# Feature products of one sample a matmul in four column strips, and a new order of turns, lookups and MLP

**Trace summary.** How to read it: one execution, slowest core, us unless ns; L and a number is a source line. 1 busy time by engine, 2 the same in 40 slices (tenths; PEclk the granted TensorE clock), 3 DMA queues, 4 the chain that set the end, 5 groups by cost and what they waited for, 6 DMA issues and landing times.

```text
span 428.1 us, 9812 instructions
## 1 busy us (share of the span) xinstructions
PE 346.2 (81%) x4060; PEld 322.0 (75%) x4060; DVE 218.0 (51%) x446; ACT 160.5 (37%) x282; POOL 277.2 (65%) x284
## 2 busy tenths in 40 slices
PE   0557898759998899949997499966999699949637
PEld 0557897749997889849996499856899599949535
DVE  2567988552575447742575417744177525730210
ACT  2544155312454234412453035421245224532512
POOL 6777777777777777777777756777277775730000
PEclk9999899888999899978999599996999789988969
DMA  6995572573235824563346523465133741240030
GB/s 177 261 227 148 111 214 82 141 158 80 70 107 107 151 57 88 128 138 75 76 109 104 129 63 57 110 136 105 33 89 105 136 101 43 86 102 0 10 62 0
DMA packets 52867, 44.66 MB, mean 104 GB/s; under 512 B 33420, under 2 KB 44948, under 8 KB 52824
## 3 DMA queue, kind: packets, MB, share of 16 engines
q1 hardware_dynamic: 35880, 24.98, 27.8%
q0 software_dynamic: 8832, 18.11, 15.6%
q10 hardware_dynamic: 8112, 0.96, 1.5%
HBM read 38.04 MB, written 5.98 MB: 103 GB/s over the span
## 4 chain that ended last, share of the span: by engine, by line
PE 66%; DMA 12%; POOL 6%; DVE 5%; ACT 4%; issue 4%; ACTq 3%; SPq 0%; DVEq 0%
PE ps_hot L497 28%; PE ps_gram L517 11%; PE ps_mlp L542 11%; DMA pairs<-gram_scratch 8%; PE ps_mlp L548 7%; PE ps_turn L483 6%; POOL rows L460 6%; ACTq L332 3%; DMA rows<-in_tbl,idx 3%; PE ps_mlp L552 2%; ACT x_hi L571 2%; ACT x L571 2%; DVE x_lo L732 2%; DVE onehot L705 2%; DVE tab_lo L691 1%
## 5 line engine op out<-in xcount | busy, mean ns | idle before, releaser
L460 POOL DMA_INDIRECT rows<-in_tbl,idx x276 | 276.3, 1001 | 100.9 <-issue 80.5
L497 PE MATMUL ps_hot<-onehot,tab_hi 125*128 125x256 f32 x588 | 170.1, 319 | 37.5 <-DVE onehot L705 37.4
L705 DVE TENSOR_SCALAR onehot<-ids_b,row_no 125x512 fp32r<-125x512 int32 (+1 forms) x326 | 144.3, 477 | 95.4 <-PE ps_hot L497 93.5
L497 PE MATMUL ps_hot<-onehot,tab_lo 125*128 125x256 f32 x588 | 158.3, 299 | 0.0
L497 PEld LDWEIGHTS ps_hot<-onehot,tab_hi 125*128 125x128 f32 x588 | 121.6, 207 | 43.2 <-DVE onehot L705 38.9
L497 PEld LDWEIGHTS ps_hot<-onehot,tab_lo 125*128 125x128 f32 x588 | 122.3, 208 | 0.2
L517 PE MATMUL ps_gram<-x 128*54 128x54 f32 x2048 | 59.5, 215 | 7.4 <-ACT x L571 3.1
L483 PE MATMUL ps_turn<-ident,rows 128*128 128x128 f32 x292 | 47.2, 280 | 21.8 <-DMA rows<-in_tbl,idx 21.0
L517 PEld LDWEIGHTS ps_gram<-x 128*54 128x54 f32 x2048 | 55.3, 131 | 12.2 <-issue 3.8
L343 DVE COPY cells<-ps_gram 54x432 f32<-54x432 f32 x64 | 39.1, 611 | 48.4 <-PE ps_gram L517 43.6
L571 ACT ACTIVATE x<-ps_turn 128x512 f32<-128x512 f32 (+1 forms) x68 | 45.1, 666 | 39.2 <-PE ps_turn L483 39.0
(11 more groups left out here) (40 smaller groups left out, 128.1 us busy)
## 6 DMA issues: line engine op xcount, KB each, us to landing
ids_b<-in_ids_t SPq DMA_DIRECT2D x31, 256.0 KB, 6.2
gram_scratch<-cells SPq DMA_DIRECT2D x64, 91.1 KB
rows<-in_tbl,idx POOLq DMA_INDIRECT x276, 7.0
pairs<-gram_scratch SPq DMA_DIRECT2D x72, 26.0 KB
x<-in_tbl SPq DMA_DIRECT2D x3, 448.0 KB
ids_b<-in_ids_t SPq DMA_DIRECT2D x8, 128.0 KB, 4.0
rows<-in_r_dense_output SPq DMA_DIRECT2D x16, 64.0 KB
w<-in_tbl SPq DMA_DIRECT2D x2, 448.0 KB
```

Of the source, the lines that this page charges most:

```text
L460: pool.indirect_dma_start(rows[:, t % 2, row_slot[f], :], None, tables[f - 1], bass.IndirectOffsetOnAxis(ap=idx[:, t, f - 1:f], axis=0)).t ...
L497: last = nc.tensor.matmul(ps_hot[unit % 2][:, j, :], tab[0:VP, s, :], onehot[0:VP, n % OH_BUFS, j, :], start=(s == 0 and part == 0 and j = ...
L705: nc.vector.tensor_scalar(onehot[0:VP, n % OH_BUFS, 0:many, :], ids_b[0:VP, unit % IDS_BUFS, 0:many, :], row_no[UNIT_STEPS[u]][0:VP, s:s + ...
```

**Timings so far.**

| what | value |
|---|---|
| time, median of 3 runs | 430.2 us (423.87 to 436.17) |
| time of the profiled execution | 429.96 us |
| its span | 428.1 us |
| mean granted TensorE clock | 0.928 |
| TensorE matmul (PE) busy | 346.2 us (81%) |
| TensorE weight load (PEld) busy | 322.0 us (75%) |
| GpSimd (POOL) busy | 277.2 us (65%) |
| VectorE (DVE) busy | 218.0 us (51%) |
| ScalarE (ACT) busy | 160.5 us (37%) |
| DMA queues, share of 16 engines | 27.8% + 15.6% + 1.5% + 0.6% |

**Computes.**

```python
# B = 2048 samples, 26 tables of 1000 to 125000 rows, D = 128, all fp32
e = stack([tbl_n[ids[:, n]] for n in range(26)], axis=1)          # B, 26, 128
combined = concatenate([dense[:, None, :], e], axis=1)            # B, 27, 128
interactions = einsum('bfd,bgd->bfg', combined, combined)         # B, 27, 27
iu, ju = triu_indices(27, k=1)
z = concatenate([dense, interactions[:, iu, ju]], axis=1)         # B, 128 + 351
h = concatenate([z, dense], axis=1)                               # B, 607
h = maximum(h @ W_top1 + b_top1, 0)                               # 512
h = maximum(h @ W_top2 + b_top2, 0)                               # 256
y = h @ W_top3
```

**Patch.** Two things are changed together. The gram takes one sample a matmul (27x27) and puts it in one of four strips of 32 columns, so 128 matmuls a tile and not 64; a PSUM bank then holds 64 samples and not 32, a tile needs two copies of 123 partitions (one by ScalarE, one by VectorE) and not eight of 54, and the two banks are cleared once at the start, since the copies read the gaps between the strips too. In the plan, the split and the MLP of chunk c-1 stand behind the turns of the second tile of chunk c and behind 8 more hot steps, and the gram of that second tile stands behind the MLP; all of the pairs but the last chunk's are fetched from SyncE's queue. At the start, the loads of the tables and the order of their splits are moved, with a `passage` buffer of its own for one of them.

```diff
 
         return sum(len(units_of(n)) for n in range(c)) + u
 
-    TWO = 2 * F
-    GB = 8
+    GB = 16
     GBANKS = P // (4 * GB)
     FOURS = P // 4
-    HALF = P // 2
+    STRIP = P // 4
+    STRIPS = 3 * STRIP + F
     CELLS = F * F
     BLOCKS = 4 * TILES
     lines = pair_lines(F, KR)
...
         return [("mlp", c, 3, 0, k) for k in range(M2)]
 
     MLP_GROUPS = M1 + M2 + 1
-    EARLY, MORE = UNIT_STEPS[0], 12
-
-    def fetches(c):
-        return [("fetch", c, k) for k in range(KP)]
+    EARLY = UNIT_STEPS[0]
+
+
+    BEHIND, WITH_TURNS, AHEAD_OF_MLP, IN_MLP = 10, 4, 8, 4
 
     plan = []
-    for c in range(CHUNKS):
-        last = c == CHUNKS - 1
-
-        early = [] if last else hot_items(c + 1, 0, EARLY)
-        more = [] if last else hot_items(c + 1, EARLY, EARLY + MORE)
+    for c in range(CHUNKS - 1):
+        late, ahead = hot_items(c, -LATE_STEPS) if c else [], hot_items(c + 1, 0, -LATE_STEPS)
+
+        early, ahead = ahead[:EARLY + 1], ahead[EARLY + 1:]
         if c == 0:
-            plan += spread(turns(0), hot_items(0))
-            plan += grams(0) + [("low", 7)] + early + [("low", 8)] + more
+            first = hot_items(0)
+            plan += first[:6] + spread(turns(0), first[6:])
+            plan += grams(0) + [("low", 7)] + early + [("low", 8)]
         else:
-            plan += spread(turns(2 * c)[:-1], hot_items(c, -LATE_STEPS)) + turns(2 * c)[-1:]
-            plan += early[:4] + spread(grams(2 * c), fetches(c - 1)) + early[4:]
-            plan += [("split", c - 1)] + more[:9]
-            plan += mlp(c - 1, 1) + more[9:11] + mlp(c - 1, 2) + more[11:] + mlp(c - 1, 3)
-
-        fill = [] if last else hot_items(c + 1, EARLY + MORE, -LATE_STEPS)
-        plan += spread(turns(2 * c + 1), fill[:-4]) + fill[-4:]
-        plan += spread(grams(2 * c + 1), [] if c else [("w1", k) for k in slices])
-        plan += [] if last else [("dense_split", c)]
-    plan += fetches(CHUNKS - 1) + [("last_split", k) for k in slices]
-    plan += [("mlp", CHUNKS - 1, 1, m, k) for k in slices for m in range(M1)]
-    plan += mlp(CHUNKS - 1, 2) + mlp(CHUNKS - 1, 3)
+            plan += spread(turns(2 * c)[:-1], late) + turns(2 * c)[-1:] + early[:4] + grams(2 * c) + early[4:]
+        behind, ahead = ahead[:BEHIND], ahead[BEHIND:]
+        with_turns, ahead = ahead[:WITH_TURNS], ahead[WITH_TURNS:]
+        before_mlp, ahead = ahead[:AHEAD_OF_MLP], ahead[AHEAD_OF_MLP:]
+        in_mlp, ahead = ahead[:IN_MLP], ahead[IN_MLP:]
+        plan += behind + spread(turns(2 * c + 1), with_turns)
+        if c:
+            plan += [("split", c - 1)] + before_mlp
+            plan += mlp(c - 1, 1) + in_mlp[:2] + mlp(c - 1, 2) + in_mlp[2:] + mlp(c - 1, 3)
+        else:
+            plan += [("w1", k) for k in slices] + before_mlp + in_mlp
+        plan += ahead + grams(2 * c + 1) + [("dense_split", c)]
+
+
+    c = CHUNKS - 1
+    plan += spread(turns(2 * c)[:-1], hot_items(c, -LATE_STEPS)) + turns(2 * c)[-1:] + grams(2 * c)
+    plan += [("split", c - 1)] + mlp(c - 1, 1) + mlp(c - 1, 2) + mlp(c - 1, 3)
+    plan += turns(2 * c + 1) + grams(2 * c + 1)
+    plan += [("fetch", c, k) for k in range(KP)] + [("last_split", k) for k in slices]
+    plan += [("mlp", c, 1, m, k) for k in slices for m in range(M1)] + mlp(c, 2) + mlp(c, 3)
 
     def slice_rows(k):
         return P if k == KD else KR
...
         row_no_i = {n: sb(f"row_no_i{n}", [P, n], I32) for n in sizes}
         row_no = {n: sb(f"row_no{n}", [P, n], F32) for n in sizes}
         ident = sb("ident", [P, P], F32)
-        cells = sb("cells", [P, 2, TWO, FOURS], F32)
+        cells = sb("cells", [P, 2, F, FOURS], F32)
+        passage = sb("passage", [P, 10 * D], F32)
         pairs = sb("pairs", [P, KP, CHUNK], F32)
         x_hi = sb("x_hi", [P, KP + 1, CHUNK], F32R)
         x_lo = sb("x_lo", [P, KP + 1, CHUNK], F32R)
...
         y = sb("y", [1, CHUNK], F32)
 
 
-        half_cells = [cells[0:VP, n, :, :].rearrange("p c i -> p (c i)") for n in range(2)]
+        all_cells = cells[0:VP, :, :, :].rearrange("p n c i -> p (n c i)")
         spare = x[0:VP, SLOTS - 1, :, :].rearrange("p b f -> p (b f)")
         hidden_flat, w2_flat = (t[:].rearrange("p m n -> p (m n)") for t in (hidden, w2))
         stage = ([spare[:, n * 8 * D:(n + 1) * 8 * D] for n in range(3)]
-                 + half_cells + [hidden_flat[0:VP, :], w2_flat[0:VP, :]])
+                 + [all_cells, passage[0:VP, :], hidden_flat[0:VP, :], w2_flat[0:VP, :]])
 
         through = [(20, 5, 0), (12, 6, 0), (13, 0, 0), (16, 1, 0), (17, 2, 0), (5, 3, 0), (10, 6, 2), (3, 4, 0), (4, 5, 1)]
         assert [t for t, _, _ in through] == hot
         stage_of = {t: stage[st][:, 0:steps_of[t] * D] for t, st, _ in through}
-        SPARE_THROUGH, CELLS_THROUGH, HIDDEN_THROUGH, W2_THROUGH = 5, (6, 8), 9, 7
+        SPARE_THROUGH, CELLS_THROUGH, HIDDEN_THROUGH, W2_THROUGH = 5, 6, 9, 7
         w1_in = [hidden_flat[:, n * HID1:(n + 1) * HID1] for n in range(KP)] + [w2_flat[:, 0:HID1]]
         w1_again = w2_flat[:, HID1:2 * HID1]
 
...
         hot_ready = sem("hot_ready")
         hot_used = sem("hot_used")
         look_out = sem("look_out")
+        gram_clear = sem("gram_clear")
         gram_ready = sem("gram_ready")
         gram_out_a = sem("gram_out_a")
         gram_out_v = sem("gram_out_v")
...
         sp_lines = [line for n, line in enumerate(lines) if n % per_slice < 3]
         act_lines = [line for n, line in enumerate(lines) if n % per_slice >= 3]
 
-        def gram_copy(copy, t, kb, half):
-
-            mine, at = slice(half * HALF, half * HALF + TWO), kb * GB
-            return copy(cells[mine, t % 2, :, at:at + GB],
-                        ps_gram[(GBANKS * t + kb) % 2][mine, 0:GB * TWO].rearrange("p (i c) -> p c i", i=GB))
+        def gram_copy(copy, t, kb):
+
+            return copy(cells[0:STRIPS, t % 2, :, kb * GB:(kb + 1) * GB],
+                        ps_gram[kb][0:STRIPS, 0:GB * F].rearrange("p (i c) -> p c i", i=GB))
 
         def dense_of(t):
             return x[:, slot(t), :, 0].rearrange("d (i s) -> d s i", s=4)
...
                 sp.dma_start(rows[:, t % 2, 0, :], dense[t * P:(t + 1) * P, :]).then_inc(dense_up[t % 2], 16)
 
             def store_cells(t):
-                sp.wait_ge(gram_out_a, GBANKS * (t + 1))
-                sp.wait_ge(gram_out_v, GBANKS * (t + 1))
+                sp.wait_ge(gram_out_a, t + 1)
+                sp.wait_ge(gram_out_v, t + 1)
                 to = cells_of(t // TILES).rearrange("(k f e) -> k f e", k=BLOCKS, f=F)
                 for s in range(4):
-                    at = s // 2 * HALF + s % 2 * F
-                    sp.dma_start(to[t % TILES * 4 + s],
-                                 cells[at:at + F, t % 2, s % 2 * F:(s % 2 + 1) * F, :].rearrange(
-                                     "f g i -> f (g i)")).then_inc(stored[t % 2], 16)
+                    sp.dma_start(to[t % TILES * 4 + s], cells[s * STRIP:s * STRIP + F, t % 2, :, :].rearrange(
+                        "f g i -> f (g i)")).then_inc(stored[t % 2], 16)
 
             def store_y(c):
                 sp.wait_ge(mlp_out, MLP_GROUPS * (c + 1))
...
 
             of_tile = ids.rearrange("(t p) n -> p t n", p=P)
             sp.dma_start(idx[:, 0:1, :], of_tile[:, 0:1, :]).then_inc(idx_in[0], 16)
+            load_ids(0)
             load_table(0)
-            load_ids(0)
+            load_dense(0)
             load_table(1)
             load_table(2)
             load_ids(1)
-            load_dense(0)
             load_table(3)
             load_table(4)
             sp.dma_start(idx[:, 1:4, :], of_tile[:, 1:4, :]).then_inc(idx_in[1], 16)
             load_ids(2)
-            for n in range(5, len(hot)):
+
+            for n in (5, 7, 6, 8):
                 load_table(n)
             load_dense(1)
             sp.dma_start(idx[:, 4:NT, :], of_tile[:, 4:NT, :]).then_inc(idx_in[2], 16)
...
                 if kind == "gram" and what[1] == GBANKS - 1:
                     store_cells(what[0])
                     if what[0] % TILES == TILES - 1:
-                        read_pairs(nc.sync, what[0] // TILES, sp_lines)
+                        read_pairs(nc.sync, what[0] // TILES, sp_lines if what[0] == NT - 1 else lines)
                 if kind == "mlp" and what[1] == 3 and last_of_group(3, what[3]):
                     store_y(what[0])
             sp.wait_ge(y_stored, 16 * CHUNKS)
...
                     if t > 1:
                         pe.wait_ge(turn_out_v, turns_by_dve(t + 1))
                     pe.wait_ge(look_out, units_to(t // TILES + 1))
-                n = GBANKS * t + kb
-                if n >= 2:
-                    pe.wait_ge(gram_out_a, n - 1)
-                    pe.wait_ge(gram_out_v, n - 1)
+                if t == 0:
+                    pe.wait_ge(gram_clear, GBANKS)
+                elif kb == 0:
+                    pe.wait_ge(gram_out_a, t)
+                else:
+                    pe.wait_ge(gram_out_v, t)
```

(47 more changed lines are left out.)

**Outcome.** Slower: a run takes 7.5% more time than it did.

The changed kernel takes 458.85 us (median of 4 runs, 457.85 to 460.56) where the kernel before takes 428.42 us (4 runs, 423.87 to 436.17): a ratio of 1.0752, 95% interval 1.0645 to 1.086. It is slower, by 30 us. One of the four runs before, 436.17 us, fell in a slower state and is left out of the ratio. The profiled execution took 460.56 us, its span is 458.8 us and the mean granted TensorE clock 0.881.

The account below looks back on a forecast made before the run. TensorE was taken to set the pace, 81% busy, its one-hot waits due to the pairs' round trip. The sum was 430 - 30 (those waits) + 6 (new waits) = 406 us, 8 times in 10 between 391 and 440.

Parts of the forecast that it names:

- The step on the gram's cost: Gram on TensorE: 4096 records of half the columns were taken as equal in sum to the 2048 before, 59.5 us.
- The rival that was named: Gram: 27 ns is each instruction's price, 7 us more a chunk, eating the gain: 440 us; slower by over 2%: 0.24.
- The step on the pairs' wait: TensorE's one-hot waits, read as pairs' round trip: 14 hot steps and a tile's turns before the split remove about 30 us.
- The step from there to 24 us of gain: Whole kernel: 30 us of waits saved, less 6 us of possible new waits, takes 430 us to 406 us.
- the term of 6 us: New waits, for rows of the second tile and on SyncE's queue, may cost 6 us.
- The 30 us of gain: TensorE's one-hot waits at the pairs' round trip: 5 us saved in each of six chunks, about 30 us.
- The named next bound: GpSimd's gathers come next: 1.29 us each, 44 us for a chunk's 34, so a chunk can lose at most 7 us.

**Why the prediction was wrong.**

**The outcome.** The change was forecast at 406 us (391 to 440) against 430 and took 458.85 against 428.42. Two causes make up the 30 us, each shown by a run that had one part alone: the four-strip gram in the old order took 447.19 us where the kernel before took 429.76, and the new order with the old gram 441.81. With the four-strip gram spread among other work and one more buffer for ids, the kernel took 415.84 us, inside the forecast's range.

**The main cause: TensorE ran out of instructions.** The four-strip gram has 256 matmul records and 256 weight loads a tile, twice as many as before, in one burst. Instructions came in packets of 16 KB, about 256 instructions, whose starts were never closer than 3.3 us in the trace. At that spacing the 512 of a tile take some 7 us, an estimate, where the engine worked off one block of them in 2.10 us. TensorE waited for "issue" 48.7 us in 24 times (1.3 us before). With the same matmuls spread in eight parts among other work, 9.4 us were left and the kernel took 435.11 us. The Trainium skill, page "Runtime: NRT & Kernel Launch", section "Instruction fetch mechanics", has the refill in 16 KiB blocks of 256 instructions; the trace agrees (48 packets for 12216 records). It also calls the cost of a block's end mostly hidden; here it was not (48.7 us), and the measurement decides.

**The step on the gram's cost failed.** The prediction took the gram as equal: half the stream a record, twice the records. For the matmuls that held, 55.0 us busy where it was 59.5. But the sum had no term for the way the instructions get to the engine, and the waits for them measured 48.7 us. The rival that was named (27 ns is a price of each instruction, so 3.5 us more a tile) came near in size, 48.7 us in 16 tiles being 3.0 each, but for another reason: 117 weight loads of the new gram began and ended within 1.29 us, 11 ns each. The old gram's 27 ns were no floor of the instruction. What the trace of before did show is that the old burst, 256 instructions in 3.5 us, was about one block, since 32 packets for 8120 records say how large a block is; the closest two packets there started 3.7 us apart. So the old gram was already near the closest spacing seen, and twice the instructions in one burst had to wait for theirs.

**The step on the pairs' wait was right.** TensorE's wait was read as the pairs' round trip, and moving the split behind 14 hot steps and the turns was to take it away. ScalarE's wait for pairs fell from 24.9 to 7.4 us, and between 98 and 360 us from 18.8 us to none.

**The step from there to 24 us of gain failed.** 6 us were allowed for rows and SyncE's queue. With the new order alone VectorE waited 31.7 us for ids: all 15 reads of a chunk's pairs are now issued by SyncE, the loads of ids stand behind them, and VectorE no longer spends that time at the split. Which of these weighs more is not shown. Between 98 and 360 us TensorE waited 28.2 us for one-hots before, and 28.6 us in the new order: one wait took the place of the other. A fourth buffer for ids, which puts each load one unit earlier, brought the new order from 441.81 to 416.35 us, where the kernel before took 420.06 to 436.23 in the same runs. So the term of 6 us measured about 25 (441.81 - 416.35); of that, some 15 us are waits between 98 and 360 us (one-hots 27.3 less, rows 12.7 more), and 8 us are busy time of TensorE, which fell from 352.7 to 344.7 us at a higher mean clock (0.926 to 0.942). The 30 us of gain were not reached even then: the rows, the next bound, took a part of them.

**The named next bound was right.** GpSimd's gathers were to come next. With the fourth buffer TensorE's wait for rows in the same stretch became 14.7 us (2.0 with three), and the gathers a third of the chain. The prediction had worked out 44 us of gathers a chunk; from one chunk's MLP to the next it was now 43.5 us (201.81 to 245.28).

**Costs hid one another.** In the full change the wait for ids hardly shows (one-hots 24.8 us, lower than before), since the stalls of the gram gave the ids time; with the gram spread it rose to 42.2 us. With both taken away the kernel took 415.84 us, no different from the old gram in the same order (416.35 us): fed in time, the four strips neither gain nor cost here, where the gathers set the pace; what they are worth without that bound is not shown. What stays open: why a block is not fetched earlier, and what sets the 2.2 to 2.9 us from a packet's start to the next matmul.

**What to carry to other kernels.**

Where a change makes more and smaller instructions, divide the instruction queue's packets into the engine's records, and hold a burst against the closest two packets: here 256 instructions in not under 3.3 us. A longer burst waited at each block's end, and work with long instructions placed between its parts removed most of that (48.7 to 9.4 us). When a transfer is moved to another queue or a wait is taken away, look at what that queue issues behind it: here the next loads of ids, which one more buffer let start a unit earlier.

**What was not expected of the hardware.**

At half the clock the small matmuls of the gram took about a third more time, not twice as much. In these two bursts of the changed kernel's gram (timeline of weight loads: start us, us, count, idle before), the first at a granted clock of 1.00 and the second at 0.50, the two levels of 2.4 and 1.2 GHz, the pace was 11.0 and 12.9 ns a record, the first with a short break in it:

```profile
180.97 1.29 PEld L526 LDWEIGHTS ps_gram<-x 128*27 128x27 f32 x117
...
187.01 1.21 PEld L526 LDWEIGHTS ps_gram<-x 128*27 128x27 f32 x94 [4.05 <-issue]
```

Whole blocks of 128 weight loads without a break took 1.18 us at 1.00 (the four-strip gram in the old order, at 421.50 us) and 1.58 us at 0.50 (the changed kernel, at 344.58 us), 9.2 and 12.3 ns a record. The lower clock of the burst at 187.01 began within the stall of 4.05 us ahead of it.
